# A layer of gated cross-attention and experts: the end of attention in a written-out order

### What is the reference?

```python
def layer(x, ctx, g_xattn, g_ffn):            # x (16, 256, 128), ctx (16, 1601, 128)
    q = layernorm(x) @ Wq.T + bq
    k, v = ctx @ Wk.T, ctx @ Wv.T + bv
    a = softmax(q @ k.T / sqrt(128)) @ v @ Wo.T + bo
    x = x + tanh(g_xattn) * a
    h = layernorm(x)
    logits = h @ router.T                      # 8 experts
    hs = h * sigmoid(max(logits))
    e = argmax(logits)
    moe = silu(hs @ gate[e]) * (hs @ up[e]) @ down[e]
    shared = silu(h @ sg) * (h @ su) @ sd
    return x + tanh(g_ffn) * (moe + shared)
```

### What was edited?

In every batch TensorE turns the second norm behind four score products instead of two, places and logits follow behind seven, and the output is turned and projected one product later; ScalarE's exponentials are spread in another way over its step. The shift of both norms is made as (-mean) x rstd, with the negation ahead of the power. All that follows the last batch's scores, formerly two steps of the loop (one on most engines) and a tail, is now one written list on each engine. In it the last batch's second norm is applied by VectorE as (x - mean) x rstd, without the shift. The number of tiles of each expert is made by adding 63.5 and a large number that rounds to multiples of 128, instead of comparing the count with each of the table's slots and summing. The diff, cut:

```diff
+    WHOLE = 128.0 * 2 ** 23
 # GpSimd
             def reciprocal_std2(b, par):
                 pool.tensor_scalar(mv2[:, par, :, 1], mv2[:, par, :, 1], EPS, None, ALU.add)
+                pool.tensor_scalar(mv2[:, par, :, 0], mv2[:, par, :, 0], -1.0, None, ALU.mult)
                 pool.tensor_tensor(rstd2[:, par, :], mv2[:, par, :, 1], powers[:, 0, :], ALU.pow)
                 pool.tensor_tensor(shift2[:, par, :], mv2[:, par, :, 0], rstd2[:, par, :], ALU.mult)
-                pool.tensor_scalar(shift2[:, par, :], shift2[:, par, :], -1.0, None, ALU.mult)
+            def last_rstd2():
+                wait(pool, "stats2_ready", B)
+                pool.tensor_scalar(mv2[:, 1, :, 1], mv2[:, 1, :, 1], EPS, None, ALU.add)
+                pool.tensor_tensor(rstd2[:, 1, :], mv2[:, 1, :, 1], powers[:, 0, :], ALU.pow)
-            over_batches(pool, step, 2)
+            over_batches(pool, step)
+            scale_rows(B - 4, B // 2 - 2, 0)
+            keep_xn2_lo(B - 3)
+            reciprocal_std2(B - 2, 0)
+            scatter(B - 4, 0)
+            scale_rows(B - 3, B // 2 - 2, 1)
+            scatter(B - 3, 1)
+            keep_xn2_lo(B - 2)
             scale_rows(B - 2, B // 2 - 1, 0)
+            last_rstd2()
             scatter(B - 2, 0)
-            keep_xn2_lo(B - 1)
             scale_rows(B - 1, B // 2 - 1, 1)
             scatter(B - 1, 1)
+            keep_xn2_lo(B - 1)
 # ScalarE: the list at the end
+            exponential_last(B - 1, 1)
+            exponential(B - 1, 1, 0)
+            normalize2(B - 3, 1)
+            divide_o(B - 2)
+            keep_xn2(B - 3)
+            keep_o(B - 2)
+            for k in range(1, PAIRS):
+                exponential(B - 1, 1, k)
+            exp_top(B - 3, 1)
             normalize2(B - 2, 0)
+            keep_xn2(B - 2)
             wide_silu(0, 0)
             wide_silu(0, 1)
-            keep_xn2(B - 2)
+            exp_top(B - 2, 0)
             divide_o(B - 1)
+            keep_o(B - 1)
             wide_silu(1, 0)
...
-            normalize2(B - 1, 1)
 # VectorE
-                table(lambda: dve.tensor_copy(count_f[:, :], ps_count))
-                table(lambda: dve.scalar_tensor_tensor(out=past[:, :, :], in0=by_slot(slot_f[:, :, :]), scalar=128.0,
-                                                       in1=by_expert(count_f[:, :]), op0=ALU.mult, op1=ALU.is_lt))
+                table(lambda: dve.tensor_scalar(tiles[:, :], ps_count, 63.5, WHOLE, ALU.add, ALU.add))
-                table(lambda: dve.tensor_reduce(tiles[:, :], past[:, :, :].rearrange("p j e -> p e j"), AX.X, ALU.add))
+                table(lambda: dve.tensor_scalar(tiles[:, :], tiles[:, :], WHOLE, 1.0 / 128, ALU.subtract, ALU.mult))
+            def last_normalize2():
+                wait(dve, "rstd2_ready", B)
+                for t in range(T):
+                    last = dve.tensor_scalar(xn2[1][:, t, :], X[:, B - 1, t, :], mv2[:, 1, t, 0:1], rstd2[:, 1, t:t + 1],
+                                             ALU.subtract, ALU.mult)
...
+            pick_place(B - 3, 1)
+            find_place(B - 3, B // 2 - 2, 1)
+            find_top(B - 2, 0)
+            choose(B - 2, 0)
+            invert_sums(B - 1)
             wide_hidden(0, 0)
             wide_hidden(0, 1)
-            invert_sums(B - 1)
+            pick_place(B - 2, 0)
+            find_place(B - 2, B // 2 - 1, 0)
             result(B - 1)
             statistics2(B - 1)
             statistics2_sums(B - 1, 1)
-            find_top(B - 2, 0)
-            pick_place(B - 3, 1)
-            find_place(B - 3, B // 2 - 2, 1)
-            choose(B - 2, 0)
             wide_hidden(1, 0)
+            last_normalize2()
             add_shared(0)
             wide_hidden(1, 1)
...
 # TensorE: the step
                 if has(0):
-                    scores(b, half, par, 0)
-                    scores(b, half, par, 1)
+                    for c in range(4):
+                        scores(b, half, par, c)
                 if has(-3):
                     turn_xn2(b - 3, 1 - par)
                 if has(0):
-                    scores(b, half, par, 2)
-                    scores(b, half, par, 3)
-                    scores(b, half, par, 4)
-                    scores(b, half, par, 5)
+                    for c in range(4, 7):
+                        scores(b, half, par, c)
...
 # TensorE: the list at the end
+            gate(0, 0)
+            turn_xn2(B - 3, 1)
+            up(0, 0)
+            turn_o(B - 2)
+            places(B - 4, 0)
+            logits(B - 3)
+            project(B - 2)
+            gate(0, 1)
+            up(0, 1)
+            weigh(B - 1, B // 2 - 1, 1, 0, range(0, 8))
+            places(B - 3, 1)
+            weigh(B - 1, B // 2 - 1, 1, 0, range(8, KC))
             turn_xn2(B - 2, 0)
+            weigh(B - 1, B // 2 - 1, 1, 1, range(0, 6))
+            logits(B - 2)
+            weigh(B - 1, B // 2 - 1, 1, 1, range(6, KC))
             gate(1, 0)
             turn_o(B - 1)
+            places(B - 2, 0)
             up(1, 0)
             project(B - 1)
-            places(B - 3, 1)
-            logits(B - 2)
             down(0)
             gate(1, 1)
             up(1, 1)
-            places(B - 2, 0)
+            turn_xn2(B - 1, 1)
             gate(2, 0)
-            turn_xn2(B - 1, 1)
+            logits(B - 1)
             up(2, 0)
-            logits(B - 1)
-            down(1)
+            gate(2, 1)
             places(B - 1, 1)
...
-            gate(2, 1)
             up(2, 1)
+            down(1)
```

More of the change, by code:

```diff
@@ L132, in flamingo_layer @@
         empty_i = sb("empty_i", [128, EMPTY], I32)
-        count_f = sb("count_f", [128, E])
         count_i = sb("count_i", [128, E], I32)
@@ L217, in settle, with over_batches @@
             eng.sem_inc(S["settled"], 1)
-        def over_batches(eng, step, behind):
+        def over_batches(eng, step):
             def alone(b):
@@ L229, in over_batches @@
                 step(2 * i + 2, i + 1, 0, lambda k: True)
-            for b in range(5 + E, B + behind):
+            for b in range(5 + E, B):
                 alone(b)
@@ L411, in reciprocal_std @@
                 pool.tensor_scalar(mv[:, par, :, 1], mv[:, par, :, 1], EPS, None, ALU.add).then_inc(S["veps_ready"], 1)
+                pool.tensor_scalar(mv[:, par, :, 0], mv[:, par, :, 0], -1.0, None, ALU.mult).then_inc(S["shift_part"], 1)
                 wait(pool, "veps_ready", b + 1)
@@ L414, in reciprocal_std @@
                 wait(pool, "rstd_ready", b + 1)
-                pool.tensor_tensor(shift[:, par, :], mv[:, par, :, 0], rstd[:, par, :], ALU.mult).then_inc(S["shift_part"], 1)
                 wait(pool, "shift_part", b + 1)
                 settle(pool)
-                pool.tensor_scalar(shift[:, par, :], shift[:, par, :], -1.0, None, ALU.mult).then_inc(S["shift_ready"], 1)
+                pool.tensor_tensor(shift[:, par, :], mv[:, par, :, 0], rstd[:, par, :], ALU.mult).then_inc(S["shift_ready"], 1)
             def reciprocal_std2(b, par):
@@ L423, in reciprocal_std2 @@
                 pool.tensor_scalar(mv2[:, par, :, 1], mv2[:, par, :, 1], EPS, None, ALU.add).then_inc(S["veps2_ready"], 1)
+                pool.tensor_scalar(mv2[:, par, :, 0], mv2[:, par, :, 0], -1.0, None, ALU.mult).then_inc(S["shift2_part"], 1)
                 wait(pool, "veps2_ready", b + 1)
@@ L426, in reciprocal_std2 @@
                 wait(pool, "rstd2_ready", b + 1)
-                pool.tensor_tensor(shift2[:, par, :], mv2[:, par, :, 0], rstd2[:, par, :], ALU.mult).then_inc(S["shift2_part"], 1)
                 wait(pool, "shift2_part", b + 1)
                 settle(pool)
-                pool.tensor_scalar(shift2[:, par, :], shift2[:, par, :], -1.0, None, ALU.mult).then_inc(S["shift2_ready"], 1)
+                pool.tensor_tensor(shift2[:, par, :], mv2[:, par, :, 0], rstd2[:, par, :], ALU.mult).then_inc(S["shift2_ready"], 1)
+            def last_rstd2():
+                wait(pool, "stats2_ready", B)
+                settle(pool)
+                pool.tensor_scalar(mv2[:, 1, :, 1], mv2[:, 1, :, 1], EPS, None, ALU.add).then_inc(S["veps2_ready"], 1)
+                wait(pool, "veps2_ready", B)
+                pool.tensor_tensor(rstd2[:, 1, :], mv2[:, 1, :, 1], powers[:, 0, :], ALU.pow).then_inc(S["rstd2_ready"], 1)
             def keep_xn2_lo(b):
@@ L482, in step @@
                     reciprocal_std(2, 0)
-                if type(b) is int and b == B + 1:
-                    reciprocal_std2(b - 2, par)
                 if has(-3):
@@ L490, in step @@
                     add_bias(b + 2)
-                if has(-2) and (type(b) is not int or b <= B):
+                if has(-2):
                     reciprocal_std2(b - 2, par)
@@ L612, in step @@
                     normalize2(b - 3, 1 - par)
+                if has(-1):
+                    exponential(b - 1, 1 - par, 1)
                 if has(0):
@@ L616, in step @@
                     keep_xn2(b - 3)
-                if has(-1):
```

(136 more changed lines are left out.)

### What does the profiler show before the change?

One profiled execution on the slowest core, in us unless ns is written; L12 is line 12 of the kernel. 1 busy time (PEld: TensorE's weight loads), 2 busy tenths in 40 slices (PEclk: granted clock), 3 DMA queues, 4 the chain that ended last, 5 costly groups with the idle time before them and its releaser, 6 DMA issues.

```text
span 358.6 us, 8801 instructions
## 1 busy us (share of the span) xinstructions
PE 338.3 (94%) x2320; PEld 297.1 (83%) x2321; DVE 255.2 (71%) x773; ACT 196.0 (55%) x514; POOL 173.7 (48%) x312
## 2 busy tenths in 40 slices
PE   5999999999999999999999999988986999999994
PEld 5779889889888897988988989968774888888784
DVE  2686877887888878878888687762792666676445
ACT  3354674865856748558477475466322555555320
POOL 7322033374575655745656524342660466666650
PEclk9899999999999999999999999999996999999999
DMA  6980532715516336165163361202232233322184
GB/s 209 325 249 3 184 89 95 230 53 191 159 72 227 91 136 212 36 205 156 71 223 86 117 186 42 82 7 71 71 90 51 68 84 84 88 85 75 46 319 150
DMA packets 45612, 44.98 MB, mean 125 GB/s; under 512 B 3088, under 2 KB 40096, under 8 KB 45584
## 3 DMA queue, kind: packets, MB, share of 16 engines
q1 hardware_dynamic: 43312, 39.97, 35.8%
q0 software_dynamic: 2272, 4.67, 3.9%
HBM read 36.87 MB, written 7.76 MB: 124 GB/s over the span
## 4 chain that ended last, share of the span: by engine, by line
PE 72%; ACT 8%; issue 7%; DVE 6%; POOL 4%; DMA 1%; ACTq 0%; DVEq 0%; POOLq 0%; SPq 0%
PE ps_s L1091 20%; PE ps_o L1127 16%; PE ps_s L1373 5%; ACT xn L548 4%; PE ps_s L1345 3%; DVE probs_t_all L762 3%; PE ps_s L1347 3%; PE ps_s L1346 3%; PE ps_s L1360 2%; PE ps_o L1141 2%; PE ps_q L1082 2%; PE ps_q L1104 2%; PE ps_q L1171 2%; PE ps_q L1164 2%; ACT less_max L574 2%
## 5 line engine op out<-in xcount | busy, mean ns | idle before, releaser
L1091 PE MATMUL ps_s<-q_t,ctx_raw 128*128 128x256 f32 x384 | 101.4, 385 | 0.5 <-DVE probs_t_all L762 0.3
L1127 PE MATMUL ps_o<-ctx_rows_all,probs_t_all 128*128 128x129 f32 (+1 forms) x832 | 99.8, 275 | 0.0
L1127 PEld LDWEIGHTS ps_o<-ctx_rows_all,probs_t_all 128*128 128x128 f32 (+1 forms) x832 | 97.9, 191 | 1.8 <-issue 0.3
L1091 PEld LDWEIGHTS ps_s<-q_t,ctx_raw 128*128 128x128 f32 x384 | 67.0, 192 | 6.6 <-issue 0.8
L557 ACT ACTIVATE probs_t_all<-probs_t_all 128x512 f32<-128x512 f32 x96 | 57.2, 636 | 2.9 <-DVE probs_t_all L762 2.9
L762 DVE TENSOR_TENSOR probs_t_all<-ps_s,less_max 128x512 f32<-128x512 f32 x96 | 58.6, 675 | 0.0
L475 POOL DMA_INDIRECT sorted_x<-xs,row_new x32 | 32.7, 1023 | 49.0 <-DVE row_new L831 42.4
L514 POOL DMA_INDIRECT token_y<-y_sorted,numbers x39 | 37.8, 968 | 34.0 <-DVE y_sorted L1025 19.0
L732 DVE TENSOR_TENSOR tops<-ps_s,tops 128x512 f32<-128x512 f32 x64 | 43.9, 686 | 9.4 <-PE ps_s L1091 8.1
L568 ACT ACTIVATE spread_max<-ident,neg_max 128x128 fp32r<-128x128 f32 x32 | 11.1, 394 | 42.5 <-DVE neg_max L752 42.5
L694 ACT ACTIVATE ctx_raw<-ps_s 128x256 f32<-128x256 f32 x39 | 14.9, 383 | 29.2 <-PE ps_s L1347 29.2
(11 more groups left out here) (168 smaller groups left out, 652.5 us busy)
## 6 DMA issues: line engine op xcount, KB each, us to landing
ctx_raw<-ctx_t SPq DMA_DIRECT2D x16, 800.5 KB, 6.0
ctx_rows_all<-ctx_n SPq DMA_DIRECT2D x16, 768.0 KB
x_sorted<-sorted_x SPq DMA_DIRECT2D x39, 64.5 KB
w_raw<-expert_gu SPq DMA_DIRECT2D x8, 256.0 KB, 4.4
probs_t_all<-token_y SPq DMA_DIRECT2D x4, 512.0 KB, 5.1
out<-X SPq DMA_DIRECT2D x7, 256.0 KB, 2.3
X<-x SPq DMA_DIRECT2D x1, 1536.0 KB, 9.2
token_y<-y_sorted,numbers POOLq DMA_INDIRECT x39, 2.2
```

The source lines that it names most:

```text
L1091: last = pe.matmul(ps_s[:, c * T * 128:(c + 1) * T * 128], ctx_raw[par][:, c * 128:(c + 1) * 128], q_t[par][:, :], start=True, stop=True)
L1127: last = pe.matmul(ps_o[:, t * A:(t + 1) * A], probs_t[par][0:n, c, t, :], ctx_rows[par][0:n, c, :], start=(c == 0), stop=(c == KC - 1))
```

### How fast was the old version?

| what | before |
| --- | --- |
| time, median of 3 runs | 359.96 us (359.86 to 360.22) |
| the profiled execution | 360.36 us, its span 358.6 us |
| granted TensorE clock, mean | 0.984 |
| TensorE matmul busy | 338.3 us (94%) |
| VectorE busy | 255.2 us (71%) |
| ScalarE busy | 196.0 us (55%) |
| GpSimd busy | 173.7 us (48%) |
| chain that ended last, TensorE's share | 72% |

### What happened to the run time?

Faster: a run takes 3.3% less time than it did.

The kernel after takes 347.69 us (median of 4 runs, 347.41 to 348.38), the kernel before 359.95 us beside it: 12.3 us less, ratio 0.9668 with a 95% interval of 0.9652 to 0.9684.

A forecast was written before the change was run, and what follows sets the result against it. The prediction took TensorE to bound almost everything before the rewritten stretch, where it runs short of released work. It summed 360.0 - 5 (expert stage) - 3 (clock) - 2 (batches) = 350 us, range 347.0 to 354.5.

The forecast's parts named there:

- an earlier start of the expert stage: Between attention's end and the expert stage: last scatter issued some 5 us earlier, so the expert stage starts about 5 us earlier.
- a clock that no longer falls there: Start of the expert stage: granted clock 0.59 over 7.3 us counted as a 3.0 us loss, gone with a shorter gap.
- 2 us in the batches: Steady batches: turning the second norm behind four score products hides about 2 us of 3.0 us in nine TensorE waits.
- they keep their slack: ScalarE's step in the batches: the later exponentials keep their slack; no time was given to this.
- The forecast's own rows: TensorE's waits: 3.5 us first sorted tile, 3.0 second norm's turn, 1.3 divided output, 0.5 place step.
- The step on the scatter: Behind the last batch on GpSimd: two earlier scatters go sooner, so the last is issued near 260 instead of 264.87.
- the forecast took it that they would come along: Ahead of the first sorted tile: pads, table and scatter all land close to 264, near the end of TensorE's wide products.
- Its premise that a gap of a microsecond brings no fall: Ahead of the expert stage: 0.5 to 1 us of gap stays without a clock fall, as 0.9 us waits had none.
- The way to slower that was named: New order: VectorE and ScalarE queue behind unready work, late table, 0.3 us more per batch; 363 us; slower given 0.08.

### Why the forecast of 350 us came out near, on terms of the wrong size

The forecast was 350.0 us and the kernel takes 347.7. The forecast summed three terms: 5 us for an earlier start of the expert stage, 3 us for a clock that no longer falls there, 2 us in the batches. The first two worked as described only in part and were worth less, the third was worth three times as much. So that the sum came out near is luck in good part: 4.4 us too little in one term, 1.3 us and at least 0.8 us too much in the others.

**The main cause is in the batches, and it was the smallest term.** The forecast gave 2 us to turning the second norm behind four score products instead of two, the idle time that the records show in front of that turn. The new batch steps alone, without the new end of attention, took the kernel from 359.65 to 353.24 us: 6.4 us, half of the gain. Both batch steps put back in the kernel after cost 6.9 us, the turn's place alone 5.8. The step that failed is the reading of a stall's price off the recorded idle time. With the turn alone put back behind two score products the records show 0.16 and 0.34 us of idle time in turn, but the batches last 14.23 and 14.41 us where they last 13.86 without the stall: 0.37 and 0.55. Outside the loop the list of waits has none at all; the trace shows 0.08 us in front of the turn, and the batches still last 14.16 us. Each time 0.21 us is hidden, and it is the turn itself, which takes 0.44 us behind a stall and 0.22 in a full stream. In the stream a score product starts 0.22 us behind the one before it though its record lasts 0.38, and the turn starts as early behind the last of them; behind a stall that overlap of 0.16 us is gone, and the turn's second product starts 0.05 us later. The Trainium skill, "TensorE: Matmul & The Clock Gate", in Part 2 under "Step-by-step: what each phase is for", says that a product's drain is hidden behind the fill of the next one and that a product standing alone cannot hide it; the 0.44 against 0.22 us agree. The kernel before has 0.05 to 0.1 us a batch more (14.21 to 14.51 us), from the rest of the old order.

**One step was missing: the order of ScalarE is no side matter.** The forecast said of the exponentials only that they keep their slack. With the new TensorE order and ScalarE's old one, the kernel takes 357.8 us, 10.1 more than the kernel after and 3.2 more than with both orders old (354.6). The later turn makes ScalarE's copies of its result later; two exponentials behind them then hold up the division of the output, and TensorE waits there instead, 0.50 us by the records and 0.72 us by the length of a batch. The gain belongs to the pair: with TensorE's turn back behind two scores the time is 353.5 us. What ScalarE's new spread is worth by itself, with TensorE's order wholly old, was not tried.

**The expert stage's start: 5 us forecast, 3.7 measured** (40.25 to 36.54 us from the spread of the last batch's maximum to the first expert product). The forecast's own rows don't give 5: the wait for the first tile was 3.5 us, and with 0.5 to 1 us of it left, 2.5 to 3.0 go; the rest had no row. Measured, that wait fell by 2.4 us, to 1.1, and TensorE got through the products ahead of it 1.3 us sooner, with shorter waits between. The step on the scatter was right: counted from the last batch's spread it lands 4.9 us earlier. But the pads now come last, and the forecast took it that they would come along. In the kernel before they landed only 1.8 us ahead of the scatter, and they became 2.0 us earlier; 3.8 us is all that the first tile can gain from that. By the chain they hang on the counts of tokens and on eight transfers that leave SyncE one by one, 0.5 us apart; no run moved the pads themselves. The table was not on that path: with the old tile counts the kernel takes 347.9 us, the same within the spread. What the last norm on VectorE brought was not tried by itself; TensorE waits 0.8 us for it.

**The clock: 3.0 us forecast, 2.2 in the profiles, 0.3 to 1.0 in the times.** The fall behind the gap is gone in the profile after (1.00 where it was 0.59), and the first four tiles take 3.86 instead of 6.05 us. Little of that is found in the times. Filling the same gap of the kernel before with idle products kept the clock full but gained only 1.0 us; in its profile 1.1 us was lost again later in the stage, where one tile and one scatter of results came late. And seven of 26 runs of the kernel before were granted a mean of 0.995, which leaves no room for the fall that the profile shows; they took 359.5 us in the median, against 359.9 for the six that were granted 0.984 as in the profile. The forecast counted the whole share that was not granted as lost time. Its premise that a gap of a microsecond brings no fall doesn't hold either: with the turn put back, the wait for the first tile was 0.8 us, and in the profile the clock fell to one half for 3.4 us all the same. The stretch behind the first expert product is 2.5 us shorter in the profile of the kernel after; how much of this the times owe to the clock stays open beyond that 0.3 to 1.0 us.

**The way to slower that was named**, VectorE and ScalarE queueing behind work that isn't ready, with a late table and 0.3 us more in each batch, doesn't occur in the kernel after. Something near its first half occurs when TensorE's order is changed without ScalarE's: each batch then takes 0.72 us more than in the kernel after, but the table and the first tile are not late.

### What carries over to other kernels?

A short stall that comes back in each round of a loop on TensorE is priced by the distance from start to start of one instruction, with and without the stall, and not by the idle time ahead of it: here 0.37 to 0.72 us against a recorded 0.16 to 0.50, each time 0.21 to 0.22 us more. When an instruction is moved back on one in-order engine, read what its consumer's queue does next: TensorE's new order without ScalarE's made the kernel 3.2 us slower, both together 6.9 us faster. When the last of several conditions is moved ahead, look up when each of the others is met: the pads, 1.8 us ahead of the scatter before, took its place at the end of the chain, and a shorter table brought nothing. And a low granted clock in one profile is priced by the times of runs with and without it: 2.2 us of the first tiles were 0.3 to 1.0 us of time here.

### What did the runs show of the hardware?

The clock's fall at the start of the expert stage did not follow from the length of the wait for the first tile alone. Over the first 7.3 to 7.7 us of that stage the granted clock was 0.59 in the profile of the kernel before, behind a 3.5 us wait for the first tile; 0.77 with the new batch steps alone, behind 3.6 us; 0.77 with the turn put back, behind 0.8 us; and 1.00 in the profile of the kernel after, behind 1.1 us, with both batch steps as before, behind 0.9 us, and with ScalarE's step as before, behind 0.8 us. With the 3.5 us filled by idle products it was 1.00. Where it fell, it went to one half (1.2 GHz) and came back to full (2.4 GHz). In all of them TensorE had worked through the wide products before, with short waits between. Each of these is one profiled execution, and the runs of one kernel differ: the mean granted clock went from 0.984 to 0.995 over 26 runs of the kernel before, and from 0.992 to 0.999 over four with the turn put back. What decides between these cases wasn't tried.

A stall in a full stream of products cost TensorE 0.21 to 0.22 us more than the idle time recorded in front of it, alike for idle times of 0.08, 0.16, 0.34 and 0.50 us.
